# Two attention layers rewritten from whole-row stages to slots of a quarter row

**Trace summary.** How to read it: one execution, slowest core, us unless ns; L and a number is a source line. 1 busy time by engine, 2 the same in 40 slices (tenths; PEclk the granted TensorE clock), 3 DMA queues, 4 the chain that set the end, 5 groups by cost and what they waited for, 6 DMA issues and landing times. The chain is left out here.

```text
span 3693.9 us, 46369 instructions
## 1 busy us (share of the span) xinstructions
PE 3309.2 (90%) x16840; PEld 2366.8 (64%) x16840; DVE 2620.1 (71%) x4743; ACT 1302.3 (35%) x2274; POOL 1327.7 (36%) x1168
## 2 busy tenths in 40 slices
PE   8799898888459999999999999999999959989998
PEld 7655555555246766677666776677666637767776
DVE  2289999999556866677666766677667648787874
ACT  2245444444232322232222222222223225555553
POOL 0045555665323543344333533344334501111111
PEclk9899999999779999999999999999999979999999
DMA  4522222222222231222212221222222132222221
GB/s 134 145 67 69 71 83 79 70 83 72 87 74 68 67 92 61 67 72 79 75 61 75 66 84 61 75 63 88 67 63 79 58 120 72 104 78 79 86 76 38
DMA packets 173365, 286.89 MB, mean 78 GB/s; under 512 B 79681, under 2 KB 79937, under 8 KB 166481
## 3 DMA queue, kind: packets, MB, share of 16 engines
q1 hardware_dynamic: 167584, 283.11, 24.1%
q10 hardware_dynamic: 5552, 0.82, 0.1%
HBM read 219.80 MB, written 64.06 MB: 77 GB/s over the span
## 5 line engine op out<-in xcount | busy, mean ns | idle before, releaser
L91 PE MATMUL mb_ps<-mb_yh,mb_wih 128*128 128x512 f32 x1216 | 517.3, 425 | 8.9 <-ACT mb_g L995 3.8
L1057 DVE SCALAR_TENSOR_TENSOR mb_cv<-mb_ps,mb_cw,mb_cv 128x511 f32<-128x511 f32 (+2 forms) x480 | 359.1, 748 | 180.6 <-ACT mb_cv L1010 124.2
L93 PE MATMUL mb_ps<-mb_yh,mb_wil 128*128 128x512 f32 x1216 | 483.5, 398 | 0.0
L92 PE MATMUL mb_ps<-mb_yl,mb_wih 128*128 128x512 f32 x1216 | 481.4, 396 | 0.0
L943 PE MATMUL mb_ps<-mb_wo,mb_u 128*128 128x512 f32 x1024 | 453.3, 596 | 3.2 <-POOL mb_u L1222 3.2
L1210 POOL TENSOR_TENSOR mb_xw<-mb_xp,mb_lm 128x192 f32<-128x192 f32 x256 | 131.6, 514 | 827.2 <-DVE mb_xp L1139 827.2
L943 PEld LDWEIGHTS mb_ps<-mb_wo,mb_u 128*128 128x128 f32 x1024 | 194.1, 191 | 224.1 <-issue 216.6
L1214 POOL TENSOR_TENSOR mb_gm<-mb_lm,mb_g 128x512 f32<-128x512 f32 x256 | 328.9, 1285 | 0.0
L1134 DVE TENSOR_TENSOR_SCAN mb_lm<-mb_de,mb_ps 128x512 f32<-128x512 f32 x256 | 298.2, 1205 | 3.5 <-POOL mb_xw L1210 3.5
L91 PE MATMUL l_ps<-l_woh,l_ch 128*128 128x512 f32 x512 | 225.8, 441 | 68.6 <-DVE l_cl L1696 33.8
L91 PEld LDWEIGHTS mb_ps<-mb_yh,mb_wih 128*128 128x128 f32 x1216 | 230.3, 189 | 73.0 <-DVE mb_cv L1057 11.1
(11 more groups left out here) (222 smaller groups left out, 7003.7 us busy)
## 6 DMA issues: line engine op xcount, KB each, us to landing
mb_de<-scratch_decay SPq DMA_DIRECT2D x128, 512.0 KB, 4.7
mb_pb<-scratch_prefix SPq DMA_DIRECT2D x256, 128.0 KB, 3.1
l_x_in<-in_xT SPq DMA_DIRECT2D x16, 1024.0 KB, 6.3
l_xb<-in_x SPq DMA_DIRECT2D x16, 1024.0 KB, 5.4
scratch_y<-l_y SPq DMA_DIRECT2D x16, 1024.0 KB, 3.9
mb_y<-scratch_y SPq DMA_DIRECT2D x64, 256.0 KB, 4.3
scratch_o<-mb_o SPq DMA_DIRECT2D x64, 256.0 KB, 2.4
l_o_in<-scratch_o SPq DMA_DIRECT2D x16, 1024.0 KB, 5.5
```

The costliest lines, as they stand in the source:

```text
L91: e.matmul(out, w[0], x[0], start=start, stop=False)
L92: e.matmul(out, w[0], x[1], start=False, stop=False)
L93: return e.matmul(out, w[1], x[0], start=False, stop=stop)
L1057: e.scalar_tensor_tensor(out=cv[:, ring, n:S], in0=ps[:, bank, 0:S - n], scalar=cw[:, j, k:k + 1], in1=cv[:, ring, n:S], op0=ALU.mult, op1 ...
```

**Old kernel.**

| what | before |
|---|---|
| time, median of 3 (us) | 3698.16 |
| profiled execution: its own time / span (us) | 3695.75 / 3693.9 |
| TensorE (PE) busy, share of the span | 3309.2 us, 90% |
| VectorE (DVE) busy | 2620.1 us, 71% |
| ScalarE (ACT) busy | 1302.3 us, 35% |
| GpSimd (POOL) busy | 1327.7 us, 36% |
| data moved | 286.89 MB, mean 78 GB/s |

**Reference program.**

```
# layer 0: 16 heads of 32; then layer norm
s   = (x Wq + bq)(c Wk + bk)^T / sqrt(32)
s   = clip(0.5 * s * mask + 0.5 * s, -50, 50)
x   = layernorm(x + (softmax(s) (c Wv + bv)) Wo + bo) * gamma + beta
# layer 1: a Mamba-2 block (not touched), then cross attention, 8 heads of 64
h   = x + rms(y * silu(z)) Wout
s   = (layernorm(h) Wq)(c Wk)^T / 8, masked by the padding mask
out = h + (softmax(s) (c Wv)) Wo
```

**Modification.** Both attention layers become loops over 64 slots (16 rows x 4 quarters), with one step of each stage per slot, each stage a fixed number of slots behind. A quarter is four heads, or 128 queries. In layer 0 the keys are one float32 tensor, and four heads are scored by four float32 matmuls on 32 rows of the array each, in place of three fp32r products per head on zero-padded keys. Mask, clip and exponential take four heads in one instruction, in place. The layer norm's normalising step, the even half of the split of x and the low part of the queries leave VectorE (the first two go to ScalarE, the last is dropped). The quotient's steps stand between mask and clip in VectorE's order. VALUE, TOTAL, QUERY and OUT have one PSUM bank each.

In layer 1 the maximum is added as the bias of eight small exponentials that also give the sums, two VectorE passes and the block-diagonal keys go, `h` is stored to device memory and read back in place of three copies on ScalarE, and the keys are asked for five slots before they are used. The key and value stage writes layer-0 keys whole.

```diff
 def layer0(nc, a, scratch, rows):
+    SLOTS = rows * KT
+    MASK, WEIGH, DIVIDE, PROJECT, SUM, NORM, SQUARE = 1, 2, 3, 7, 8, 12, 13
+    END = SLOTS + SQUARE + 3
...
+            def score(i):                                   # TensorE
+                b, m = divmod(i, KT)
+                w.wait_ge(keys_loaded[b % 2], b // 2)
+                w.wait_ge(q_ready, i)
+                w.wait_ge(masked, i - 1)
+                for j in range(HPT):
+                    part = slice(j * HD0, (j + 1) * HD0)
+                    done = e.matmul(ps[0:C, j, :], kt[part, b % 2, m, :], qt[part, i % QR, :], start=True, stop=True)
+                done.then_inc(scored.sem, 1)
...
+            def weigh(i):
...
+                w.wait_ge(exped, i)
+                w.wait_ge(divided, i - 1)
...
+            for t in range(END):
+                if 0 <= t - MASK < SLOTS:
+                    score(t - MASK)
+                if t < SLOTS:
+                    query(t)
+                if 0 <= t - PROJECT < SLOTS:
+                    project(t - PROJECT)
+                if 0 <= t - WEIGH < SLOTS:
+                    weigh(t - WEIGH)
...
+            def divide(i):                                  # VectorE
+                w.wait_ge(guessed, i)
+                w.wait_ge(divided, i - 1)
+                e.tensor_tensor(nr[:], ps[:, TOTAL, :], rd[:], ALU.mult).then_inc(corrected.sem, 1)
+                w.wait_ge(corrected, i)
+                e.scalar_tensor_tensor(out=nr[:], in0=nr[:], scalar=2.0, in1=rd[:], op0=ALU.subtract, op1=ALU.mult).then_inc(inverse.sem, 1)
+                w.wait_ge(inverse, i)
+                w.wait_ge(c_low, i - 1)
+                e.scalar_tensor_tensor(out=cn[:], in0=ps[:, VALUE, :], scalar=-1.0, in1=nr[:], op0=ALU.mult, op1=ALU.mult).then_inc(divided.sem, 1)
...
+                    e.tensor_tensor(pt[:, i % PR, :, :], ps[0:C, 0:HPT, :], mf[:, i // KT % 2, :].unsqueeze(1).broadcast_to([C, HPT, S]), ALU.mult).then_inc(masked.sem, 1)
...
+                if 0 <= t - DIVIDE < SLOTS:
+                    divide(t - DIVIDE)
+                if 0 <= t - MASK < SLOTS:
+                    i = t - MASK
+                    w.wait_ge(masked, i)
+                    e.tensor_scalar(pt[:, i % PR, :, :], pt[:, i % PR, :, :], CLAMP, -CLAMP, ALU.min, ALU.max).then_inc(clipped.sem, 1)
...
+                if 0 <= t - SUM < SLOTS:
+                    add_rest(t - SUM)
...
 def layer1(nc, a, scratch, out, rows):
+    SLOTS = rows * TQ
+    NORM, TURN, QUERY, SCORE, SPREAD, VALUE, PROJECT = 4, 5, 9, 13, 15, 19, 24
+    END = SLOTS + PROJECT + 1
...
+            for t in range(END):                            # TensorE
+                if 0 <= t - SCORE < SLOTS:
+                    score(t - SCORE)
+                if 0 <= t - SPREAD < SLOTS:
+                    spread_weights(t - SPREAD)
+                if 0 <= t - TURN < SLOTS:
+                    turn(t - TURN)
+                if 0 <= t - VALUE < SLOTS:
+                    value(t - VALUE)
+                if 0 <= t - QUERY < SLOTS:
+                    query(t - QUERY)
+                if 0 <= t - PROJECT < SLOTS:
+                    project(t - PROJECT)
...
+                    for j in range(2):                      # ScalarE
+                        for m in range(KT):
+                            done = e.activation(sc[:, i % SR, j, m, :], sc[:, i % SR, j, m, :], ACT.Exp, bias=mx[:, i % SR, j, m:m + 1],
+                                                accum_out=sm[:, i % SR, j, m:m + 1])
...
+                if t >= SCORE - 5 and (t - SCORE + 5) % TQ == 0 and (t - SCORE + 5) // TQ + 1 < rows:
+                    load_keys((t - SCORE + 5) // TQ + 1)    # SyncE
```

More of the change, by code:

```diff
@@ L306, in layer0 @@
[L306 to L310, removed]
+        bq_scaled, ones_set = s.one("bq_scaled"), s.one("ones_set")
+        xT_loaded = [s.dma(f"xT{k}_loaded") for k in range(KT)]
@@ new lines, in layer0 @@
+        x_high, x_low = s.one("x_high"), s.one("x_low")
+        keys_loaded, values_loaded = ([s.dma(f"{n}{i}_loaded") for i in range(2)] for n in ("keys", "values"))
+        mask_loaded, factor = s.dma("mask_loaded"), s.one("factor")
+        q_summed, q_ready, scored, masked, clipped, exped = (s.one(n) for n in ("q_summed", "q_ready", "scored", "masked", "clipped", "exped"))
+        weighed, logged, guessed, corrected, inverse, divided = (s.one(n) for n in ("weighed", "logged", "guessed", "corrected", "inverse", "divided"))
@@ L343, in values_out @@
[L343 to L373, removed]
-                    for k in range(KT):
-                        w.wait_ge(c_low, b, k)
-                        w.wait_ge(wo_low, 0, k)
-                        last = mm3(e, ps[:, 6 + q % 2, :], [c_[:, k, q * P:(q + 1) * P] for c_ in cs], [w_[:, k, :] for w_ in wo], k == 0, k == KT - 1)
-                    last.then_inc(projected.sem, 1)
-                    yield
-                    yield
-                yield
@@ L383, in tensor_program @@
-            turns(ORDER, LAGS, rows, A=scores, B=values_out)
+            def score(i):
[7 more added lines that the diff above has]
+                done.then_inc(scored.sem, 1)
@@ new lines, in query @@
+            def query(i):
+                b, m = divmod(i, KT)
+                for k in range(KT):
+                    w.wait_ge(wq_low, k)
+                    w.wait_ge(x_low, b * KT + k)
+                    w.wait_ge(q_ready, i - 1)
+                    done = mm3(e, ps[:, QUERY, :], [w_[:, k, m * P:(m + 1) * P] for w_ in wq], [x_[:, b % 2, k, :] for x_ in xs], k == 0, k == KT - 1)
+                done.then_inc(q_summed.sem, 1)
+            def weigh(i):
+                b, m = divmod(i, KT)
+                w.wait_ge(values_loaded[b % 2], b // 2)
+                w.wait_ge(ones_set)
+                w.wait_ge(exped, i)
+                w.wait_ge(divided, i - 1)
+                for j in range(HPT):
+                    h = HPT * m + j
+                    e.matmul(ps[j * HD0:(j + 1) * HD0, VALUE, :], v[:, b % 2, h * HD0:(h + 1) * HD0], pt[:, i % PR, j, :], start=True, stop=True)
+                for j in range(HPT):
+                    done = e.matmul(ps[j * HD0:(j + 1) * HD0, TOTAL, :], ones[:], pt[:, i % PR, j, :], start=True, stop=True)
+                done.then_inc(weighed.sem, 1)
@@ new lines, in project @@
+            def project(i):
+                b, q = divmod(i, TQ)
+                w.wait_ge(summed, i - 1)
+                for k in range(KT):
+                    w.wait_ge(wo_low, k)
+                    w.wait_ge(c_low, b * KT + k)
+                    done = mm3(e, ps[:, OUT, :], [c_[:, b % 2, k, q * P:(q + 1) * P] for c_ in cs], [w_[:, k, :] for w_ in wo], k == 0, k == KT - 1)
+                done.then_inc(projected.sem, 1)
+            for t in range(END):
[7 more added lines that the diff above has]
+                    weigh(t - WEIGH)
@@ L469, in scalar_program, with split_x, guess @@
-            turns(ORDER, LAGS, rows, X=load_split, A=scores, B=values_out, C=normalise)
+            e.preload_act_table_set("natural_log_exp_and_others")
+            def split_x(i):
+                b, k = divmod(i, KT)
+                w.wait_ge(xT_loaded[k], b)
+                w.wait_ge(q_summed, last(b - 2))
+                e.activation(xs[0][:, b % 2, k, :], x_in[:, k, :], ACT.Copy).then_inc(x_high.sem, 1)
+            def guess(i):
+                w.wait_ge(weighed, i)
+                w.wait_ge(inverse, i - 1)
+                e.activation(rd[:], ps[:, TOTAL, :], ACT.Ln).then_inc(logged.sem, 1)
+                w.wait_ge(logged, i)
+                e.activation(rd[:], rd[:], ACT.Exp, scale=-1.0).then_inc(guessed.sem, 1)
@@ new lines, in root @@
+            def root(b, v_, y_, ready, log, guess_):
+                w.wait_ge(ready, b)
+                e.activation(y_[:], v_[:], ACT.Ln).then_inc(log.sem, 1)
+                w.wait_ge(log, b)
+                e.activation(y_[:], y_[:], ACT.Exp, scale=-0.5).then_inc(guess_.sem, 1)
+            for k in range(KT):
+                split_x(k)
+                w.wait_ge(wq_loaded[k])
+                e.activation(wq[0][:, k, :], raw["wq"][:, k, :], ACT.Copy, scale=HD0 ** -0.5).then_inc(wq_high.sem, 1)
@@ new lines, in split_weight, with mask_factor @@
+            def split_weight(name, k, whole, loaded, high, low, scale):
+                w.wait_ge(loaded[k])
+                w.wait_ge(high, k)
+                e.scalar_tensor_tensor(out=whole[1][:, k, :], in0=raw[name][:, k, :], scalar=scale, in1=whole[0][:, k, :].bitcast(F32),
+                                       op0=ALU.mult, op1=ALU.subtract).then_inc(low.sem, 1)
+            def mask_factor(b):
+                w.wait_ge(mask_loaded, b)
+                w.wait_ge(masked, last(b - 2))
+                e.tensor_scalar(mf[:, b % 2, :], m_in[:], 0.5, 0.5, ALU.mult, ALU.add).then_inc(factor.sem, 1)
@@ L628, in normalise, with split_x @@
-            def normalise(b):
-                for q in range(TQ):
```

(270 more changed lines are left out.)

929 lines of the change are left out of this document (283 added, 646 removed).

**After the run.** The edit cost 2.6% of the run time.

The kernel after takes 3793.87 us (median, 3793.17 to 3794.7) against 3697.88 us for the kernel before on the same chip: 1.026 times as long, 95% interval 1.0242 to 1.0278. The profiled execution has a span of 3792.7 us.

What follows compares the result with a forecast made beforehand. VectorE was to bound layer 0 and TensorE layer 1. Layer 0 gave minus 90 us (131 saved, about 40 given back), layer 1 minus 40, the key stage perhaps 3: 3568 us, between 3490 and 3650 in 8 cases of 10.

Steps and rivals of the forecast that it cites:

- The step that failed: Layer 0: VectorE still bounds with 35 to 37 us of work, 39.5 us per row with waits, 9.9 us per slot.
- The way to a slower kernel: Layer 0: single banks chain values, logarithm, quotient, next values; 12.5 us a slot, kernel about 3780 us; chance of slower 0.10.
- the forecast's own gain of 43 us in layer 1 and the key stage: Layer 1 and key stage: minus 40 us from TensorE's idle 8%, and perhaps 3 us in the key stage.
- Minus 40 us was forecast for layer 1: Layer 1: TensorE bounds; only its idle 8%, some 55 us, can be had, and the deep pipeline gives back part.
- The 3 us forecast for the key stage: Key stage: the change gives perhaps 3 us.
- A second term of the forecast: Layer 0: partly filled slots at the ends give back about 40 of the 131 us that sixteen rows save.
- The four-head scores: Layer 0, TensorE: 16 short float32 matmuls per row, about 4 us if four run side by side, replacing 48 fp32r products.

**Why the prediction was wrong.**

The forecast was 3568 us, faster by 130; measured were 3794 us, slower by 96.

**Main cause: layer 0 became a ring through the projection's single PSUM bank, 14.1 us a slot where 9.9 were forecast.** VectorE's addition of input and bias to the projection, which empties that bank, stands behind the mask, the quotient and the clip of the same slot. TensorE's projection waits for the addition, and TensorE gives the next scores, for which the mask waits, only after the projection. So VectorE's and TensorE's steps run one after the other: in one of the shorter slots mask 2.20, quotient 2.05, clip 1.13, addition 0.74, projection 4.53, values 1.85 and scores 1.17 us, 13.67 together. With the 0.68 us addition alone moved to the head of the slot, the kernel took 3595.09 us for 3793.87, 199 less, and the slot 10.94 us.

**The step that failed: "So VectorE still bounds, at 35 to 37 us of work; with waits inside the slot I take 39.5 us per row".** The work came out as forecast: in a like stretch of layer 0 VectorE was busy 158 of 250 us for 231 before, which at 14.1 us a slot is about 36 us a row. But the step allowed only 0.6 to 1.1 us a slot for waits (2.5 to 4.5 a row), and VectorE waited 5.6 us a slot for the scores, and TensorE 3.9 for the addition. So VectorE did not bound, and its saved work was not saved time. The order in which each engine takes up its steps was not followed round the ring.

The Trainium skill, "TensorE: Matmul & The Clock Gate", section "What's actually happening", says that the array's clock is halved by default and that being busy releases it; the two spacings here, 0.43 and 0.23 us, and the run with the added products agree.

**The way to a slower kernel was named, with the wrong ring.** The forecast's strongest way to the other side was a chain through the values' single banks, 12.5 us a slot and 3780 us, at a chance of 0.10. That time lies near the measured one by chance. The sum behind it, 850 us for 763 in layer 0, leaves out the forecast's own gain of 43 us in layer 1 and the key stage; with that it gives about 3742 us. And the chain is not that one: from 300 to 800 us the values never waited for the quotient, moving the addition, which those banks do not see, took 3.16 us off each slot, and moving the quotient behind the clip, which makes it end later, added only 0.3. The values' banks do count once the addition is early: then the values wait 1.2 us a slot for the quotient. What a second bank would give there was not tried.

**Layer 1 was right, the key stage nearly.** Minus 40 us was forecast for layer 1, and from the Mamba block's last output to the end it is 677.8 us for 715.4, minus 38. TensorE is busy 298 of 300 us there at the full clock. The 3 us forecast for the key stage did not come; it ends as before.

**The sizes, without the ring.** With the addition at the head of the slot the whole kernel takes 3595 us, where 3568 were forecast, and layer 0 has 10.94 us a slot for 9.9. VectorE does not bound even there: it is busy 185 of 250 us. Its addition waits 2.9 us a slot for GpSimd's sum of input and bias, and TensorE's values 1.2 us for the quotient; which of the two, or whether both in one chain, sets the 10.94 us stays open. A second term of the forecast was off the other way and hid part of this. It gave back 40 us for partly filled slots at the ends, and no such loss shows: 64 slots of 10.94 for 11.92 us are 63 us less, and all up to the Mamba block's first output came 63 us earlier (1109.2 for 1171.8); in the kernel after, 64 slots of 14.10 are 139 us more, and it came 137 later. So 64 slots of 1.04 us too much are 67 us, and the 40 that did not come leave about the 27 by which 3595 lies above 3568.

The four-head scores, put at about 4 us a row if four run side by side, did so: 1.17 us a slot, 4.7 a row.

**What to carry to other kernels.**

When the work of several quarters is interleaved on engines that keep their order, follow each single buffer round once: from the step that empties it, to what stands before that step on its engine, to what gives those steps their input. If that comes back to the engine that fills the buffer, the slot is at least as long as the sum of the ring, however idle the engines are; here one instruction of 0.68 us, put ahead of 5.4 us of other steps, was worth 199 us. Then look again: with that ring gone, waits for GpSimd and for the values' bank took its place. Put the step that empties a single bank first in the slot. Two engines that each wait for the other once a slot, with no engine near full, are the sign in the profile.

**What had not been expected of the hardware.**

- Added work made the kernel faster: 768 more fp32r products (12 a slot) put into a wait took 99 us off (3793.87 to 3694.97), and the granted clock rose from 0.86 to 1.00.
- The float32 scores of four heads, on 32 rows of the array each, run side by side: the eight records of 512 columns, some 0.65 us each, end within 1.10 us, where the three fp32r products of one head took about 0.7 us. The Trainium skill, "TensorE: Matmul & The Clock Gate", section "Measured speedup vs the span model", gives a 3.07 times speedup for four such tiles; no run here has them one by one, so the speedup is not shown; the overlap of the records is.
- A VectorE instruction with both inputs in SBUF can take far longer while GpSimd works: the quotient's middle step took 692 ns where no GpSimd instruction overlapped it, and 1204 ns on average where one did, with the quotient put behind the clip.
- An exponential of 77 columns with bias and sum costs far more than its columns. Groups of ScalarE in layer 1 of the kernel after, 3115 to 3792 us:

```profile
L1432 ACT ACTIVATE l_sc<-l_sc,l_mx 128x77 f32<-128x77 f32 x512 | 176.4, 353 | 24.4 <-DVE l_mx L1521 24.4
L1432 ACT ACTIVATION_READ_ACCUMULATOR l_sc<-l_sc,l_mx 128x1 f32 x512 | 98.9, 193 | 0.0
```

Eight of them with the reading of their sums take 8 x (353 + 193) ns = 4.4 us a slot, where the kernel before did the 616 columns in one instruction of 0.72 us and left the sums to VectorE. It did not set the pace here: ScalarE was busy 198 of 300 us and TensorE 298.
